# Rows 0 and 1 of each cross attention prepared in the tail of the attention before it, with nine idle products at the entry

### What does this kernel compute?

```python
def _L0_xattn_ref(q, k, v, Wq, bq, Wk, bk, Wv, bv, Wo, bo):
    HEADS, D_MODEL, D_K = 16, 256, 16
    qh = (q @ Wq + bq).reshape(B, LQ, HEADS, D_K).transpose(0, 2, 1, 3)
    kh = (k @ Wk + bk).reshape(B, LKV, HEADS, D_K).transpose(0, 2, 1, 3)   # LKV = 375
    vh = (v @ Wv + bv).reshape(B, LKV, HEADS, D_K).transpose(0, 2, 1, 3)
    scores = jnp.einsum('bhqd,bhkd->bhqk', qh, kh) / np.sqrt(D_K)
    attn = jax.nn.softmax(scores, axis=-1)
    out = jnp.einsum('bhqk,bhkd->bhqd', attn, vh)
    return out.transpose(0, 2, 1, 3).reshape(B, LQ, D_MODEL) @ Wo + bo
...
    x = x + _L0_attn_ref(_layernorm(x, axis=-1), ...)
    x = x + _L0_xattn_ref(_layernorm(x, axis=-1), ctx_512, ctx_512, ...)
    x = x + _L0_ffn_ref(_layernorm(x, axis=-1), ...)
    x = x + _L1_attn_ref(_layernorm(x, axis=-1), ...)
    x = x + _L1_xattn_ref(_layernorm(x, axis=-1), ctx_512, ...)
    x = x + _L1_ffn_ref(_layernorm(x, axis=-1), ...)
```

### Which lines change?

The tiles and semaphores that rows 0 and 1 need move into a class `CrossStart`, which is made ahead of the preceding attention. That attention now runs, in its last steps, the layer norm, the turn, the query and key products, their copies and the spreading transfers of rows 0 and 1 of the coming cross attention, in banks that its own rows have left; its GpSimd fills the tiles with ones and zeros in the middle of the stage and computes the scales of rows 0 to 3. The cross attention begins one step later in its loop, with the bias rows and nine idle products (before: five in layer 0, nine in layer 1, behind the first queries), and then the first round of scores. The copies of the bias rows move behind the first maximum.

```diff
-def line_attention(nc, g, A):
+class CrossStart:
+
+
+    ROWS = 2
+    RB, VB = 3, 2
+    K_DMAS, Q_DMAS = 2, 3
...
+    def fill(self, pool, part):
+
+        if part < self.RB:
+            pool.memset(self.kT[:, part], 1.0).then_inc(self.ones_set, 1)
+        elif part == self.RB:
+            pool.memset(self.qT[:, :, :, :], 0.0).then_inc(self.zeros_set, 1)
+        else:
+            pool.memset(self.zeros[:, :, :], 0.0).then_inc(self.zeros_set, 1)
+            pool.memset(self.vb[:, :, :, :, HD:HD + 1].rearrange("p u c h e -> p (u c h) e"), 1.0).then_inc(self.v_set, 1)
...
+    def keys(self, pe, g, b, m, bank):
+        pe.matmul(bank[:, 0:CL], g.wk_x[:, self.layer, m * P:(m + 1) * P], g.cT[:, b, :],
+                  start=True, stop=True).then_inc(self.k_made, 1)
...
+    def spread_keys(self, sp, b, m):
+        sp.wait_ge(self.k_copied, 2 * b + m + 1)
+        reused(sp, self.shifted, H // 2 * (b - self.RB + 1))
+        sp.wait_ge(self.ones_set, b % self.RB + 1)
+        for k in range(2):
+            sp.dma_start(self.kT[0:P:2, b % self.RB, 2 * m + k, :], self.kU[64 * k:64 * k + 64, b % 2, m, :]) \
+                .then_inc(self.k_spread[self.RB * m + b % self.RB], 16)
+
+    def spread_queries(self, sp, b):
+        sp.wait_ge(self.q_copied, b + 1)
+        reused(sp, self.shifted, H // 2 * (b - self.RB + 1))
+        sp.wait_ge(self.zeros_set, 2)
+        sp.dma_start(self.qT[1:P:32, b % self.RB, :, :], self.zeros[:, :, :]).then_inc(self.q_spread[b % self.RB], 16)
+        for k in range(2):
+            sp.dma_start(self.qT[0:P:2, b % self.RB, k:QUADS:2, :], self.qU[64 * k:64 * k + 64, b % 2, :, :]) \
+                .then_inc(self.q_spread[b % self.RB], 16)
+
+    def spread_first(self, sp):
+
+        self.spread_queries(sp, 0)
+        self.spread_keys(sp, 0, 0)
+        self.spread_keys(sp, 0, 1)
+        self.spread_keys(sp, 1, 0)
+        self.spread_queries(sp, 1)
+        self.spread_keys(sp, 1, 1)
+
+
+def line_attention(nc, g, A, xa):
 
     ph = Phase(nc, "line")
     C2 = 2 * H
@@ -273,6 +387,7 @@
         @block.sync
         def _(sp):
             load_constants(sp, g, A)
+            xa.spread_first(sp)
...
+                if t == NB + 1:
+                    xa.queries(pe, g, 0, b_proj)
                 if on(t - 3):
...
+                if t == NB + 2:
+                    pe.wait_ge(rooted, 2 * NB)
+                    xa.keys(pe, g, 0, 1, bs[:, 0, :])
...
+                if t == NB + 1:
+                    pe.wait_ge(xa.q_copied, 1)
+                    xa.keys(pe, g, 0, 0, b_proj)
+                if t == NB + 3:
+                    xa.keys(pe, g, 1, 1, bs[:, 2, :])
...
+                if t == NB:
+                    pe.wait_ge(v_copied, NB)
+                    pe.wait_ge(g.cross_in, 16 * CROSS_DMAS)
+                    xa.turn(pe, g, 0, b_proj)
+                if t == NB + 2:
+                    pe.wait_ge(xa.k_copied, 1)
+                    xa.turn(pe, g, 1, b_proj)
+                    xa.keys(pe, g, 1, 0, bs[:, 1, :])
...
@@ -530,12 +676,21 @@
                     normalise(t - 4)
                 if on(t - 2):
                     k_copy(t - 2)
+                if t == NB + 1:
+                    xa.copy_queries(dve, 0, b_proj)
+                    xa.norm(dve, g, 1)
+                if t == NB + 3:
+                    xa.copy_queries(dve, 1, b_proj)
                 if on(t + 2):
                     normed_row(t + 2)
                 if on(t):
                     exterior(t)
                 if on(t - 1):
                     unit_lines(t - 1)
+                if t == NB - 2:
+                    dve.wait_ge(g.cross_in, 16 * CROSS_DMAS)
+                    xa.scale_bias(dve, g)
+                    xa.norm(dve, g, 0)
                 if t % 4 == 0 and t < 12:
                     row_stats(t // 4 + 1)
...
@@ -571,23 +726,20 @@
                 pool.tensor_tensor(inv[:, b % 2], ss[:, b % 2], g.nhalf[:, :], ALU.pow).then_inc(inv_done, 1)
                 if b % 4 == 0 and b < 12:
                     group_scales(b // 4 + 1)
+                if 3 <= b < 3 + 5:
+                    xa.fill(pool, b - 3)
+                if b == 12:
+                    pool.wait_ge(x_stats, 8)
+                    xa.scale(pool, g, 0)
     ph.close()
 
 
-def cross_attention(nc, g, layer, xn_dram):
...
                     last.then_inc(shifted, 1)
-                elif on(sb):
-                    if sb == 0 and sp == 0:
+                elif on(sb) and PAIRS * sb + sp > 0:
+                    if sb == 0 and sp == 1:
                         pe.wait_ge(br_set, 1)
                     idle_products(bm[:, 0:P], 1)
 
...
                 logits(t - 2)
 
-            keys(0, 0)
-            for t in range(-3, NB + 2):
+            for t in range(-2, NB + 2):
...
-                if on(t + 2) and t > -2:
+                if later(t + 2):
                     keys(t + 2, 0)
-                if on(t + 2):
                     x_turn(t + 2)
...
-                if on(t + 2):
-                    queries(t + 2)
-                    if t == -2:
-                        bias_rows()
-                        idle_products(bp[:, 0, 0:P], 5 + 4 * layer)
+                if later(t + 2):
+                    xa.queries(pe, g, t + 2, bx)
...
+                if t == -2:
+                    bias_rows()
+                    idle_products(bp[:, 0, 0:P], 9)
                 round_of(t, 5)
...
-                if on(t + 2):
+                if later(t + 2):
                     keys(t + 2, 1)
...
@@ -1081,28 +1159,23 @@
                         maximum(sb, sp)
                     if slot == 0 and on(t - 2):
                         finish(t - 2)
-                    if slot == 2 and on(t + 2):
-                        q_copy(t + 2)
-                        if t == -2:
-                            bias_copies()
+                    if slot == 2 and later(t + 2):
+                        xa.copy_queries(dve, t + 2, bx)
+                    if slot == 5 and t == -2:
+                        bias_copies()
                     if slot == 3 and on(t - 2):
...
                         normalise(t - 1)
-                    if slot == 6 and on(t + 3):
-                        normed_row(t + 3)
-                        if t == -3:
-                            first_tiles()
+                    if slot == 6 and later(t + 3):
+                        xa.norm(dve, g, t + 3)
 
         @block.gpsimd
         def _(pool):
-            row_scales(pool, g, rstd)
...
-            for u in range(1, RB):
-                pool.memset(kT[:, u], 1.0).then_inc(ones_set, 1)
+            for n in range(1, 4):
+                xa.scale(pool, g, n)
             if layer == 0:
                 pool.iota(g.em8[:, :, :], [[0, NB], [1, NE]], base=-NE, channel_multiplier=0, allow_small_or_imprecise_dtypes=True)
...
                     queries_keys(t)
+                if t == NB + 1:
+                    pe.wait_ge(conv_based, NB)
+                    pe.wait_ge(g_copied, NB)
+                    xa.keys(pe, g, 1, 0, bvg)
                 if on(t - 2):
                     inverse_spread(t - 2)
...
                 if on(t - 1):
                     keys_values(t - 1)
                     q_turn(t - 1)
...
+                    xa.keys(pe, g, 0, 0, bv)
                 if on(t):
                     values(t)
...
+                if t == NB - 1:
+                    pe.wait_ge(x_t, NB)
+                    xa.turn(pe, g, 0, ba)
+                if t == NB + 1:
+                    xa.queries(pe, g, 1, ba)
+                    pe.wait_ge(xa.k_copied, 1)
+                    xa.keys(pe, g, 1, 1, bv)
...
+                if t == NB:
+                    pe.wait_ge(roped, 3 * NB)
+                    xa.keys(pe, g, 0, 1, bqk)
                 if on(t - 1):
                     numerators(t - 1)
+                if t == NB:
+                    pe.wait_ge(xa.q_copied, 1)
+                    xa.turn(pe, g, 1, ba)
...
@@ -1507,6 +1619,11 @@
             for b in range(3, NB):
                 base(b)
                 row_scale(b - 1)
+                if b < 3 + 5:
+                    xa.fill(pool, b - 3)
+                if b == NB - 3:
+                    pool.wait_ge(x_stats, 8)
+                    xa.scale(pool, g, 0)
...
                     sp.dma_start(yg[:, 2 * n:2 * n + 2, k, :], rows.rearrange("(b t) d -> t b d", t=S)).then_inc(y_in[n], 16)
+            xa.spread_first(sp)
     ph.close()
```

More of the change, by code:

```diff
@@ L164, in persistent @@
     return g
[L167 to L173, removed]
 def layer_norm(dve, g, out, b):
@@ L440, in _ @@
                     u_copy(t - 3)
+                if t == NB + 2:
+                    xa.copy_keys(act, g, 0, 1, bs[:, 0, :])
                 if on(t - 4):
                     ao_copy(t - 4)
+                if t == NB:
+                    xa.copy_turned(act, 0, b_proj)
+                if t == NB + 1:
+                    xa.copy_keys(act, g, 0, 0, b_proj)
+                if t == NB + 2:
```

(67 more changed lines are left out.)

118 lines of the change are left out of this document (79 added, 39 removed).

### Where does the old version spend its time?

One profiled execution on the slowest core, in us unless ns is written; L12 is line 12 of the kernel. 1 busy time (PEld: TensorE's weight loads), 2 busy tenths in 40 slices (PEclk: granted clock), 3 DMA queues, 4 the chain that ended last, 5 costly groups with the idle time before them and its releaser, 6 DMA issues. The chain is left out here.

```text
span 1420.9 us, 34587 instructions
## 1 busy us (share of the span) xinstructions
PE 1257.5 (89%) x13568; PEld 1018.4 (72%) x13568; DVE 702.4 (49%) x1744; ACT 555.1 (39%) x1246; POOL 444.2 (31%) x654
## 2 busy tenths in 40 slices
PE   5999889999996399999994999799999999369996
PEld 2666467777775399999983777457777777369996
DVE  4786456666653522222223999435666665512332
ACT  2777145555553022222212554115555555112221
POOL 5986301001001266656543221200000000146662
PEclk9999799999998599999997999659999999679998
DMA  7000111111110589999963000001111121469993
GB/s 249 2 3 1 24 31 38 43 37 43 38 32 18 197 307 349 344 344 346 323 247 104 1 1 1 15 21 34 44 44 44 46 53 31 102 233 356 354 364 142
DMA packets 61355, 177.89 MB, mean 125 GB/s; under 512 B 20608, under 2 KB 41953, under 8 KB 46756
## 3 DMA queue, kind: packets, MB, share of 16 engines
q0 software_dynamic: 22176, 141.55, 27.9%
q1 hardware_dynamic: 39044, 34.46, 9.4%
HBM read 147.62 MB, written 12.85 MB: 113 GB/s over the span
## 5 line engine op out<-in xcount | busy, mean ns | idle before, releaser
L1005 DVE TENSOR_REDUCE xa_mx<-xa_ps_s 112x2 f32<-112x750 f32 x246 | 231.5, 941 | 200.2 <-PE xa_ps_s L708 197.9
L921 ACT ACTIVATE xa_p<-xa_ps_p 125x672 f32<-125x672 f32 x248 | 181.3, 731 | 210.9 <-PE xa_ps_p L714 210.9
L714 PE MATMUL xa_ps_p<-xa_qT,xa_kT 32*125 32x112 f32 x2976 | 226.7, 282 | 24.9 <-DVE xa_mx L1005 9.9
L714 PEld LDWEIGHTS xa_ps_p<-xa_qT,xa_kT 32*125 32x125 f32 x2976 | 187.0, 184 | 76.4 <-ACT xa_p L921 60.6
L708 PE MATMUL xa_ps_s<-xa_kT,xa_qT 32*112 32x375 f32 x984 | 223.1, 530 | 2.5 <-DMA xa_qT<-xa_qU 2.5
L1833 PEld LDWEIGHTS ex_ps_h<-ex_xT,ew_w 128*128 128x128 f32 x1792 | 211.7, 194 | 4.8 <-issue 2.0
L1833 PE MATMUL ex_ps_h<-ex_xT,ew_w 128*128 128x128 f32 x1792 | 212.2, 277 | 1.3 <-ACT ex_xT L1863 1.3
L1844 PE MATMUL ex_ps_y<-ew_w,ex_hT 128*128 128x256 f32 x896 | 202.7, 379 | 0.0
L1844 PEld LDWEIGHTS ex_ps_y<-ew_w,ex_hT 128*128 128x128 f32 x896 | 165.9, 190 | 20.3
L1867 ACT ACTIVATE ex_hT<-ex_ps_h,ew_w 128x128 f32<-128x128 f32 x224 | 70.1, 364 | 280.5 <-PE ex_ps_h L1833 280.5
L1879 DVE TENSOR_SCALAR ex_hT<-ex_ps_h,ew_w 128x128 f32<-128x128 f32 x224 | 68.3, 347 | 162.5 <-PE ex_ps_h L1833 162.5
(11 more groups left out here) (307 smaller groups left out, 1996.9 us busy)
## 6 DMA issues: line engine op xcount, KB each, us to landing
xa_kT<-xa_kU SPq DMA_DIRECT2D x128, 93.8 KB, 2.2
xa_qT<-xa_qU SPq DMA_DIRECT2D x64, 56.0 KB
xn<-xa_x SPq DMA_DIRECT2D x32, 112.0 KB, 2.2
lin_yg<-ys SPq DMA_DIRECT2D x16, 224.0 KB, 5.3
cT<-in_ctxT SPq DMA_DIRECT2D x4, 750.0 KB, 8.3
xa_qT<-xa_nmT SPq DMA_DIRECT2D x128, 1.8 KB
x<-in_x SPq DMA_DIRECT2D x4, 448.0 KB, 6.2
xn<-x SPq DMA_DIRECT2D x16, 112.0 KB, 2.1
```

Source lines behind the costliest of these rows:

```text
L714: return pe.matmul(shift_banks(b, pair)[0:CT, i, c * S:(c + 1) * S], kT[r:r + 32, b % RB, n, c * CT:(c + 1) * CT], qT[r:r + 32, b % RB, n, ...
L921: act.activation(p[slot][:, :, :], shift_banks(t, slot)[0:CT, :, 0:NC3 * S], ACT.Exp).then_inc(exped, 1)
L1005: dve.tensor_reduce(mx[:, b % 2, j:j + 2, n], score_banks(b, pair)[0:S, :, 0:CL], AX, ALU.max).then_inc(maxed, 1)
```

### How fast was the old version?

| what | us |
|---|---|
| median of 3 runs | 1411.0 |
| the profiled execution, its own time | 1422.62 |
| its span | 1420.9 |
| PE busy | 1257.5 (89%) |
| DVE busy | 702.4 (49%) |
| ACT busy | 555.1 (39%) |
| POOL busy | 444.2 (31%) |
| mean granted clock of TensorE | 0.933 of full speed |
| first instruction of the cross attention's block, layers 0 and 1 | 153.15 and 906.41 |

### What happened to the run time?

New time over old: 1.0081, so slower.

| | us | runs |
|---|---|---|
| before, median | 1413.07 (1408.89 to 1430.92) | 33 |
| after, median | 1428.53 (1417.56 to 1454.11) | 33 |
| ratio after/before | 1.0081, 95% interval 1.006 to 1.0103 | |
| profiled execution, before | 1422.62, span 1420.9, clock 0.933 | 1 |
| profiled execution, after | 1426.62, span 1424.9, clock 0.936 | 1 |

The kernel became slower, where 17 us less were forecast. The ratio, 0.8% or 11 us, is of the means of the runs within 1.5% of the fastest of their kernel; the medians are 15.5 us apart. The difference between the two comes from the kernel before, whose times lie in two groups: 22 of its 33 runs between 1408 and 1418 us, 11 between 1423 and 1431. Its profiled execution belongs to the upper one, so the two traces differ by only 4.0 us of span. Of the 33 runs of after one lies under 1419 us.

A forecast was written before the change was run, and what follows sets the result against it. Bound by a chain of latencies at each cross attention entry and TensorE's clock; 6 + 24 - 8 = 22 us gained if layer 1 keeps full clock, 10 if not; leaning to the first, less a few us: 1394 us, range 1382 to 1407.

The forecast's parts named there:

- the fills on GpSimd: Line attention ahead of layer 0: the sum 6 + 24 - 8 held no term of its own for GpSimd's fills.
- the tail was charged 4 us per layer: Tails of the preceding attentions: 12 us of new products each, most in idle time, charged 4 us per layer.
- layer 0 was given full clock in its first rounds: Layer 0, first score to first shifted product: about 17 us at full clock, a gain of 3 us more.
- the way to the other side: Both layers drop clock; layer 0 at 0.50 loses 10 us in its rounds and more behind: 1418 us; no separate chance given.
- the gap ahead of the first shifted product: Both layers: TensorE still idles almost 2 us ahead of the first shifted product, and the clock may fall there.
- a wait of 1.66 us for the query transfers: Layer 1 entry: this wait follows the idle products, and the clock then stays at 0.50; without it, 16 us gained.
- 24 us of gain in layer 1: Layer 1, if it keeps full clock: 6 us at the entry, 16 in the rounds, 2 in slow rounds behind 950.
- not 16: Layer 1, first score to first shifted product: 33.2 us becomes about 17 at full clock, a gain of 16 us.
- 2 less were counted on: Layer 1, behind 950 us: a gain of 2 us in slow rounds.
- The entry up to the first score: Both cross attention entries: about 6 us left in layer 0 and 4 in layer 1, so 3 and 6 us less.

### Why was the prediction wrong?

The forecast was 1394 us, 17 less than before. Measured were medians of 1428.5 us against 1413.1 beside it, and in the means 0.8% or 11 us more (ratio 1.0081, interval 1.006 to 1.0103).

**The main cause is layer 0. The moved work lengthens its line attention by 10 us and shortens the entry behind it by 2.7, and TensorE's clock falls to half in the first rounds there, which it did not before. Layer 1 gives no gain in the medians to pay for it.** With the change in layer 0 alone the kernel took 1.0122 times the time before (1.0027 to 1.0217), about 17 us more; with it in layer 1 alone 0.9972 times (0.9922 to 1.0022), about 4 us less. In the traces the linear attention, the first stage past all of layer 0, is 15.0 us later. With the copies of the bias rows moved ahead of the first maximum, layer 0's rounds kept full clock in the trace, and the way from entry to first shifted product took 23.1 us instead of 31.5.

**The first step that failed: the fills on GpSimd weren't in the sum.** In the line attention GpSimd has little slack: a power of 5.45 us and an addition of 0.7 fill the early steps, and in most later ones it waits only 0.90 us. The new fills of the key and query buffers, 6.0 us in all and 1.34 for one of 128x1500 elements, go in between. The last power starts 5.0 us later, 0.7 of that from the start-up and 4.3 from the longer loop. With the fills moved ahead of the loop, first power to last took 104.4 us, where the kernel before has 104.0 and the changed one 108.3. The ratio to the kernel before went from 1.0081 to 1.0041 (0.9993 to 1.009), which fits but isn't clear of the noise.

**The second: the tail was charged 4 us per layer, since "most fits into idle time".** Layer 0's tail grew by 5.0 us beside the fills; layer 1's by about 2. Idle time of TensorE was not the measure. In ScalarE's program a copy of a turned row stood ahead of exponentials: it waited 2.12 us, the exponentials started late, and TensorE's next turn waited 1.03 us for them. This is read from the trace; no run took it out alone. At the end SyncE's transfers held the barrier for 0.7 us after VectorE had finished; with the last five issued behind the barrier TensorE's wait there fell from 3.23 to 2.13 us.

**The third: layer 0 was given full clock in its first rounds.** It had it before: 19.6 us from the first score to the first shifted product. Changed, the granted clock was 0.97 until 174.9 us and then 0.50 for 19.6 us with TensorE busy for 19.30 of them, and the stretch took 25.3 us. The prediction had named a layer 0 at half clock as the way to the other side, at 1418 us, but its range ended at 1407. It had also named another trigger, the gap ahead of the first shifted product; the clock fell at 174.9 us, 20 us before that product. And it took a wait of 1.66 us for the query transfers as what stood ahead of the fall in layer 1. The change removed that wait, and the clock fell in all seven changed entries of layer 1 that were traced. The Trainium skill ("TensorE: Matmul & The Clock Gate", the section "A second HAM failure mode: psum-queue depth-cycling") describes the clock swinging between its two levels where TensorE idles briefly and often between groups of products. The traces here agree only in part: short waits of 0.45 to 1.44 us stand between entry and fall, but the half clock then lasted through 19.6 us in which TensorE was busy for all but 0.3. No run shows that the waits cause the falls.

**The fourth: 24 us of gain in layer 1 were read from one trace that wasn't the usual run.** The trace has a first stretch of rounds of 33.2 us at a clock of 0.50 to 0.53 in layer 1, and the change does shorten the way from the entry to the first shifted product there, from 43.6 to 26.2 us, 17.4 less. But that traced execution took 1422.6 us where the median was 1411.0. A second trace of the unchanged kernel, at 1423.2 us, has the same slow stretch and lies as far above its own median. With layer 1 alone changed the profiled execution was 14 us below that of before, and yet the medians were 1414.2 and 1411.9, and the runs under 1419 us took 1411.2 and 1411.5 on average. So the usual run of before seems not to have the slow stretch. The clocks say the same: 19 of 25 runs of before took 1411.5 us on average at a mean clock of 0.944, the other 6 1428.5 at 0.930, and the difference of 0.014 is as much as 40 us at half clock instead of full, which is what the traced entry of layer 1 amounts to (43.6 us at clocks of 0.50 to 0.63). It is inferred all the same: no trace shows a run of before from the lower group, and each of the three traces that hold the old entry of layer 1 has the slow stretch, 33 to 34 us. Even against that trace the rounds gave 11.6 us and not 16, as half clock held for 9.8 us of them, and what follows them took 4 us more where 2 less were counted on.

**What was right.** The entry up to the first score became shorter by 2.7 us in layer 0 and 5.8 in layer 1, forecast were 3 and 6. The wait ahead of the first shifted product, taken as nearly 2 us, was 1.50 us in layer 1, and the clock did fall behind it: 0.51 from 950 to 960 us. TensorE's busy time stayed, 1257.5 and 1257.1 us.

**The sum as it should have stood,** from the traces, for layer 0: +5.0 (the loop, mostly fills) +5.0 (tail and barrier) -2.7 (entry) +5.7 (rounds at half clock) +2 behind them, which is 15. For layer 1, in the means: -4, which these runs can't tell from zero. Together that is 11, as measured, but it mixes two traces with a ratio of means, so the close fit is partly luck.

The recorded clocks divide the loss in another way. In 25 runs of the kernel before, 17.0 us of time go with 0.014 of mean clock. The changed kernel's runs, without the one of 1454.11 us, took 1427.8 us at 0.935 on average, and those 25 took 1415.6 at 0.941, which is 12 us less. In that proportion, an estimate, the lower clock accounts for 8 of the 12, and 4 to 5 are left at equal clock. The terms above that don't hang on a fall come to nearly the same: +5.0, +5.0 and -2.7 in layer 0, +2 and -5.8 ahead of the first score in layer 1, which is 3.5. So the larger part of the loss is the clock. Layer 0 is again where it comes from: with layer 1 alone changed the mean clock stayed at 0.941, and with layer 0 alone changed it was 0.928, in four runs.

**Still open: what makes the clock fall 6 to 12 us after the entry.** It fell in the first rounds of 13 of the 14 changed entries that were traced. With VectorE's bias copies moved ahead of its first maximum layer 0 kept 1.00 and took 23.1 us from entry to first shifted product instead of 31.5, while layer 1 fell in the same run. With the fills moved as well it fell in layer 0 too. TensorE kept busy up to the barrier, and the last transfers moved behind the barrier, didn't stop it either. What changes between these kernels is above all how often a run is short. Under 1419 us lie 22 of 33 runs of the kernel before and 1 of 33 of the changed one, but 6 of 10 with the bias copies moved, 3 of 10 with the fills moved, 9 of 10 with both, 6 of 10 with TensorE kept busy and 6 of 10 with the transfers moved. One trace per kernel shows what a fall costs and not how often it comes, so small shifts of time at the entry may tip it; that, and which of them would, is not settled.

### What carries over to other kernels?

Work that is moved to hide it must go to an engine that has slack in each step of the stage it joins, and must stand in that engine's program behind what others wait for: 6.0 us of fills on the engine that paced the loop cost 4.3, and one early copy held up exponentials and turns. Before a slow stretch of a trace is counted as gain, the trace's own time and mean clock are to be set against those of the other runs; here the time was 11 us above the median, and the 24 us forecast for layer 1 became 4, with an interval that holds zero. Where parts of a change act on the clock they are measured together: two edits of about 6 us each gave 8 together, and the clock fell again in a stretch where one of them alone had kept it. The mean granted clock of each run, set beside its time, tells how much of a difference is clock.

### What did the runs show of the hardware?

- Half clock holds through dense work. The granted clock was 0.50 for 19.60 us while TensorE was busy for 19.30, and four float32 score products took 1.59 us instead of 0.89.
- With bias copies and fills both moved, a fall came in layer 0 though no wait since the entry was over 0.45 us; with the bias copies alone moved, layer 0 had a wait of 0.62 us and kept 1.00.
- The first products behind a barrier can run at half clock: after 3.23 and 4.25 us of idle time there nine idle products took 4.21 us, after 2.31 us 3.32, and after 1.46 or 2.13 us 2.27. That the idle time alone decides this isn't shown.
- GpSimd took 5.43 to 5.50 us for the power of 112x32 float32 values, and 1.34 us to fill 128x1500.
- The same kernel's times on one core fall into two groups: 19 of 25 runs took 1411.5 us on average at a mean granted clock of 0.944, 6 took 1428.5 at 0.930.
